# Last attention of a perceiver block: loads in 256 KB slices behind the transposes, the high halves of the probabilities transposed at once

### What is the reference?

```python
x = x + _L0_xattn_ref(_layernorm(x), ctx_4096, ...)
x = x + _L0_attn_ref(_layernorm(x), ...)
x = x + _L0_ffn_ref(_layernorm(x), ...)       # gate, up and down weights dequantised
x = x + _L1_xattn_ref(_layernorm(x), ctx_4096, Wq, Wk, Wv, Wo)
x = x + _L1_attn_ref(_layernorm(x), ...)      # a gated feed-forward and a series
x = x + _L1_ffn_ref(_layernorm(x), ...)

def _L1_xattn_ref(latents, context, Wq, Wk, Wv, Wo):      # 8 x 32 latents, 8 x 512 context rows
    hidden_states = jnp.concatenate([context, latents], axis=1)
    q = latents @ Wq                                      # 32 heads of 128
    k, v = hidden_states @ Wk, hidden_states @ Wv         # 4 heads of 128, each for 8 query heads
    attn = softmax(q k^T / sqrt(128))                     # over 544 positions
    return (attn @ v).reshape(b, q_len, 4096) @ Wo
```

### Which lines change?

Context slices and panel slices of 256 KB are issued one at a time, one an item, behind the transposes of that item, each as soon as its part of the landing buffer is free. The high half of the probabilities is transposed as soon as ScalarE has written it, with semaphores of its own, and ScalarE and VectorE each wait for the half whose buffer they overwrite. The value tails are issued by ScalarE. TensorE waits for a quarter of a context's split instead of all of it, and for the query remainders that an operation needs. Panels are split at other items, some from item 15 on, the last at 61 instead of 62, and their halves lie at other places. In the first feed-forward the scaling and splitting of the down weights move to later tiles.

```diff
-PARTS_AT = (0, 0, 1, 2, 2, 3, 4, 5, 5, 7, 8, 8)
-DOWN_SPLIT_AT = {2: 0, 5: 1, 7: 2, 10: 3}
+PARTS_AT = (0, 0, 1, 2, 2, 3, 6, 6, 7, 8, 8, 9)
+DOWN_SPLIT_AT = {5: 0, 7: 1, 9: 2, 11: 3}
...
-CONTEXT_AT = {4: 5, 13: 6, 23: 7}
-VALUES_AT = {9: 3, 17: 4, 25: 5, 33: 6, 41: 7}
-LOAD_PANEL_AT = {5: 0, 34: 1, 40: 3, 43: 2, 48: 4, 54: 5, 56: 6, 58: 7}
-PANEL_AT = dict(enumerate((33, 35, 37, 39, 41, 43, 45, 47, 50, 51, 52, 53, 53, 54, 54, 55,
-                           55, 56, 56, 57, 57, 58, 58, 59, 59, 60, 60, 60, 61, 61, 62, 62)))
+VALUES_AT = {9: 3, 17: 4, 26: 5, 33: 6, 41: 7}
+CONTEXT_FROM = {4: 0, 5: 4, 6: 13, 7: 26}
+PANEL_FROM = (8, 22, 33, 38, 43, 47, 51, 55)
+PANEL_LAND = ((2, 64), (2, 128), (0, 304), (2, 192), (1, 304), (0, 368), (2, 256), (1, 368))
+PANEL_AFTER = {1: 0, 3: 1, 5: 2, 6: 3, 7: 4}
+PANEL_AT = dict(enumerate((15, 17, 19, 21, 31, 33, 34, 35, 45, 45, 46, 46, 47, 47, 48, 48,
+                           49, 50, 50, 51, 52, 53, 53, 54, 56, 56, 57, 57, 60, 60, 61, 61)))
...
             def transposes(n):
                 p, r = n // 2, n % 2
                 cols = slice(r * P, (r + 1) * P)
+                sp.wait_ge(p_hi, n + 1)
+                if p >= 2:
+                    sp.wait_ge(pv_ready, p - 1)
+                sp.dma_start_transpose(pT_hi[p % 2][:, :, cols], p_half[r][:, 0:CTX]).then_inc(pT_hi_in[r], 16)
                 sp.wait_ge(p_lo, n + 1)
                 sp.wait_ge(p_dup, n + 1)
-                if p >= 2:
-                    sp.wait_ge(pv_ready, p - 1)
-                sp.dma_start_transpose(pT_hi[p % 2][:, :, cols], p_half[r][:, 0:CTX]).then_inc(pT_in[n % 4], 16)
-                sp.dma_start_transpose(pT_lo[p % 2][:, :, cols], p_rest[r]).then_inc(pT_in[n % 4], 16)
+                sp.dma_start_transpose(pT_lo[p % 2][:, :, cols], p_rest[r]).then_inc(pT_lo_in[r], 16)
+            def context_slice(b, k):
+                if b == RING + 1:
+                    sp.wait_ge(lo_done, KT * (CSEQ[b] - 1))
+                else:
+                    sp.wait_ge(lo_done, KT * CSEQ[b - 2] + k + 1)
+                u = land_of(CSEQ[b])
+                load(land[u][:, k], cT_v[:, b, k], land_in[u])
+            def panel_slice(c, k):
+                if c == 0:
+                    sp.wait_ge(qp_ready, 2 * NPANEL)
+                elif c in PANEL_AFTER:
+                    sp.wait_ge(panel_split, KT * PANEL_AFTER[c] + k + 1)
+                else:
+                    sp.wait_ge(lo_done, KT * CSEQ[5 + c // 2] + k + 1)
+                u = PANEL_LAND[c][0]
+                load(land[u][:, k], wo_v[:, c, k], land_in[u])
...
             for n in range(B * NITEM - 1):
                 transposes(n + 1)
-                if n in CONTEXT_AT:
-                    load_context(CONTEXT_AT[n])
-                if n in VALUES_AT:
-                    load_values(VALUES_AT[n])
-                if n in LOAD_PANEL_AT:
...
-                    load_panel(c)
+                for b, start in CONTEXT_FROM.items():
+                    if start <= n < start + KT:
+                        context_slice(b, n - start)
+                for c, start in enumerate(PANEL_FROM):
+                    if start <= n < start + KT:
+                        panel_slice(c, n - start)
...
# ScalarE: the high half waits for its own transpose
                 if n >= 2:
-                    wait_transposed(act, n - 2)
+                    wait_hi_transposed(act, n - 2)
...
             exp_of(1, 1)
+            prob_hi(0)
             queries(NPANEL - 3)
-            prob_hi(0)
...
                 if n + 2 < B * NITEM:
                     exp_of(n + 2, r)
+                if n in VALUES_AT:
+                    fetch_values(VALUES_AT[n])
...
# VectorE
-            queries(NPANEL - 3)
...
             def prob_lo(n):
                 r = n % 2
                 dve.wait_ge(p_hi, n + 1)
+                if n >= 2:
+                    wait_lo_transposed(dve, n - 2)
...
+            for i in range(2):
+                query_half(NPANEL - 3, i, 6 + i)
             prob_lo(0)
+            split_lo_of(QSEQ[NPANEL - 1], range(KT))
...
# TensorE
-                    if half >= 3:
-                        pe.wait_ge(qp_lo, 2 * (NPANEL - 2) + half - 2)
+                    pe.wait_ge(qp_lo, 2 * (NPANEL - 2) + half - (2 if half >= 3 else 3))
...
-                if u % NITEM == 0 and k == 0:
-                    pe.wait_ge(lo_done, KT * (CSEQ[u // NITEM] + 1))
+                if u % NITEM == 0:
+                    pe.wait_ge(lo_done, KT * CSEQ[u // NITEM] + k + 1)
...
-                    if NPANEL - 2 <= n + 2 < NPANEL:
+                    if n + 2 < NPANEL:
                         pe.wait_ge(qp_lo, 2 * (n + 3))
...
             queries(NPANEL - 3)
-            pe.wait_ge(qp_lo, 2 * (NPANEL - 2))
```

More of the change, by code:

```diff
@@ L252, in program @@
         land = [at(kb, KT, 512) for kb in (187, 195, 4)]
-        wo_at = [(16, 20), (32, 36), (80, 84), (104, 108), (112, 116), (88, 92), (24, 40), (96, 100)]
+        wo_at = [(16, 32), (20, 36), (104, 108), (24, 40), (88, 92), (80, 84), (112, 116), (96, 100)]
         wo_hi = [at(kb, KT, 512, dtype=F16) for kb, _ in wo_at]
@@ L369, in program @@
         p_dup = sem("p_dup")
-        pT_in = [sem(f"pT_in{i}") for i in range(4)]
+        pT_hi_in = [sem(f"pT_hi_in{i}") for i in range(2)]
+        pT_lo_in = [sem(f"pT_lo_in{i}") for i in range(2)]
         wv0_in = sem("wv0_in")
@@ L451, in unit_bank, with wait_hi_transposed, wait_lo_transposed, latent_values @@
             return fill_bank(u - EARLY + LATE_Q)
-        def wait_transposed(engine, n):
-            engine.wait_ge(pT_in[n % 4], 32 * (n // 4 + 1))
+        def wait_hi_transposed(engine, n):
+            engine.wait_ge(pT_hi_in[n % 2], 16 * (n // 2 + 1))
+        def wait_lo_transposed(engine, n):
+            engine.wait_ge(pT_lo_in[n % 2], 16 * (n // 2 + 1))
         def panel_chunks(n):
             return [chunk for chunk, at_item in PANEL_AT.items() if at_item == n]
+        cT_v = dram["ctxT"].rearrange("b (t p) n -> p b t n", p=P)
+        def latent_values(engine, b):
+            rows = slice(S * (b % 4), S * (b % 4) + S)
+            for part, half in enumerate((vl_hi, vl_hi, vl_lo)):
+                engine.dma_start(vb[b % RING][part * S:(part + 1) * S], half[rows, b // 4]).then_inc(vb_in[b % RING], 16)
         block = ctx.enter_context(nc.Block())
@@ L467, in load @@
                 sp.dma_start(dst, src).then_inc(signal, 16)
-            cT_v = dram["ctxT"].rearrange("b (t p) n -> p b t n", p=P)
             wq_v = dram["wq"].rearrange("(t p) (c n) -> p c t n", p=P, c=NPANEL)
-            wo_v = dram["wo"].rearrange("(c t p) n -> p c t n", p=P, c=NPANEL)
             def load_landing(seq, src):
                 load(land[land_of(seq)], src, land_in[land_of(seq)])
[L476 to L479, removed]
             load(x, dram["x"].rearrange("(t p) n -> p t n", p=P), x_in)
@@ L521, in _ @@
                     for b in range(RING):
[L522 to L538, removed]
+                        latent_values(sp, b)
+            sp.wait_ge(lo_done, KT * (CSEQ[RING] - 1))
+            load_landing(CSEQ[RING], cT_v[:, RING])
             def transposes(n):
@@ L543, in transposes @@
                 cols = slice(r * P, (r + 1) * P)
+                sp.wait_ge(p_hi, n + 1)
+                if p >= 2:
+                    sp.wait_ge(pv_ready, p - 1)
+                sp.dma_start_transpose(pT_hi[p % 2][:, :, cols], p_half[r][:, 0:CTX]).then_inc(pT_hi_in[r], 16)
                 sp.wait_ge(p_lo, n + 1)
                 sp.wait_ge(p_dup, n + 1)
-                if p >= 2:
-                    sp.wait_ge(pv_ready, p - 1)
-                sp.dma_start_transpose(pT_hi[p % 2][:, :, cols], p_half[r][:, 0:CTX]).then_inc(pT_in[n % 4], 16)
-                sp.dma_start_transpose(pT_lo[p % 2][:, :, cols], p_rest[r]).then_inc(pT_in[n % 4], 16)
+                sp.dma_start_transpose(pT_lo[p % 2][:, :, cols], p_rest[r]).then_inc(pT_lo_in[r], 16)
+            wo_v = dram["wo"].rearrange("(c t p) n -> p c t n", p=P, c=NPANEL)
+            def context_slice(b, k):
[14 more added lines that the diff above has]
+                load(land[u][:, k], wo_v[:, c, k], land_in[u])
             sp.wait_ge(pad_ready, 2)
@@ L570, in _ @@
             load(fg, dram["ffn_gate"].rearrange("(t p) n -> p t n", p=P), w5_in[1])
-            wait_transposed(sp, B * NITEM - 2)
-            wait_transposed(sp, B * NITEM - 1)
+            for n in (B * NITEM - 2, B * NITEM - 1):
+                wait_hi_transposed(sp, n)
+                wait_lo_transposed(sp, n)
             for i, name in enumerate(("up_w", "gate_w")):
@@ L685, in tail_twice @@
                 pool.wait_ge(p_hi, n + 1)
+                if n >= 2:
+                    wait_lo_transposed(pool, n - 2)
                 pool.tensor_copy(p_rest[r][:, KVL:KVL + 2 * S].rearrange("p (a s) -> p a s", a=2),
@@ L721, in split_hi_of @@
                 if 0 in chunks:
-                    act.wait_ge(land_in[u], 16 * (seq // 2 + 1))
```

(25 more changed lines are left out.)

### Where does the old version spend its time?

The page is one execution under the profiler, slowest core; times in us unless marked ns, Lnnn a source line. Parts: engine busy times, 40 slices in busy tenths (PEclk is TensorE's granted clock), DMA queues, the critical chain, the costliest instruction groups (busy, mean ns, idle before and its releaser), DMA issues.

```text
span 560.2 us, 10799 instructions
## 1 busy us (share of the span) xinstructions
PE 521.7 (93%) x4264; PEld 316.1 (56%) x4264; DVE 382.9 (68%) x735; ACT 316.9 (57%) x603; POOL 124.5 (22%) x288
## 2 busy tenths in 40 slices
PE   4779989979999999879999999999999969999997
PEld 4337854545554688755545555555455535589453
DVE  4766788777795457676657667767668873896224
ACT  3871865746573556576657666767668762635100
POOL 1330150357553000212221122111212210400000
PEclk9889999979999999999999999999999999999999
DMA  7999111002002236658484575487784978490001
GB/s 264 387 390 347 48 30 48 2 8 70 4 2 75 76 102 222 183 84 227 92 160 88 82 164 85 90 152 162 162 165 85 230 144 311 172 379 12 1 0 37
DMA packets 106033, 74.83 MB, mean 134 GB/s; under 512 B 79904, under 2 KB 83232, under 8 KB 105856
## 3 DMA queue, kind: packets, MB, share of 16 engines
q1 hardware_dynamic: 105408, 74.15, 49.3%
q10 hardware_dynamic: 576, 0.01, 0.1%
HBM read 53.95 MB, written 0.52 MB: 97 GB/s over the span
## 4 chain that ended last, share of the span: by engine, by line
PE 62%; DVE 15%; DMA 9%; SPq 5%; ACT 5%; POOL 2%; issue 2%; ACTq 0%; DVEq 0%; POOLq 0%
PE ps L1590 17%; PE ps L1592 16%; PE ps L1591 16%; DMA mem<-mem 7%; PE ps L1764 4%; SPq L548 3%; DVE mem L1126 2%; DMA mem<-in_ctxT 2%; DVE mem L1405 2%; PE ps L1989 2%; SPq L467 1%; PE ps L1638 1%; PE ps L2008 1%; SPq L549 1%; ACT mem L769 1%
## 5 line engine op out<-in xcount | busy, mean ns | idle before, releaser
L1590 PE MATMUL ps<-mem 128*128 128x512 f16 (+5 forms) x880 | 270.8, 317 | 16.1 <-DVE mem L1126 5.3
L1591 PE MATMUL ps<-mem 128*128 128x512 f16 (+5 forms) x880 | 276.6, 317 | 0.0
L1592 PE MATMUL ps<-mem 128*128 128x512 f16 (+5 forms) x880 | 269.8, 317 | 0.0
L1590 PEld LDWEIGHTS ps<-mem 128*128 128x128 f16 (+2 forms) x880 | 86.1, 98 | 77.2 <-issue 10.7
L1592 PEld LDWEIGHTS ps<-mem 128*128 128x128 f16 (+2 forms) x880 | 86.1, 98 | 56.0 <-issue 1.1
L1591 PEld LDWEIGHTS ps<-mem 128*128 128x128 f16 (+2 forms) x880 | 85.1, 98 | 52.4 <-issue 1.8
L1388 DVE TENSOR_REDUCE mem<-ps 128x1 f32<-128x544 f32 x64 | 46.0, 720 | 43.4 <-PE ps L1592 43.1
L974 ACT ACTIVATE mem<-mem 128x544 f16<-128x544 f32 x64 | 47.6, 745 | 36.5 <-DMA mem<-mem 29.4
L1405 DVE SCALAR_TENSOR_TENSOR mem<-mem 128x544 f16<-128x544 f32 x64 | 51.1, 799 | 21.6 <-ACT mem L974 21.3
L964 ACT ACTIVATE mem<-ps,mem 128x544 f32<-128x544 f32 x64 | 45.2, 706 | 14.0 <-POOL mem L673 13.8
L744 ACT ACTIVATE mem<-ps 128x512 f16<-128x512 f32 x64 | 38.0, 593 | 26.3 <-PE ps L1592 26.1
(11 more groups left out here) (173 smaller groups left out, 595.6 us busy)
## 6 DMA issues: line engine op xcount, KB each, us to landing
mem<-in_wo SPq DMA_DIRECT2D x9, 1024.0 KB, 5.9
mem<-in_ctxT SPq DMA_DIRECT2D x8, 1024.0 KB, 6.4
mem<-in_wq SPq DMA_DIRECT2D x8, 1024.0 KB, 5.4
mem<-in_ctx SPq DMA_DIRECT2D x7, 1024.0 KB, 14.5
mem<-in_ffn_gate SPq DMA_DIRECT2D x1, 2496.0 KB, 8.7
mem<-in_ffn_up SPq DMA_DIRECT2D x1, 2496.0 KB, 13.0
mem<-in_ffn_down SPq DMA_DIRECT2D x1, 2304.0 KB, 9.3
mem<-in_wq SPq DMA_DIRECT2D x1, 2048.0 KB, 15.6
```

The source lines that it names most:

```text
L1590: pe.matmul(dst, l_hi, r_hi, start=first, stop=False)
L1591: pe.matmul(dst, l_hi, r_lo, start=False, stop=False)
L1592: return pe.matmul(dst, l_lo, r_hi, start=False, stop=last)
```

### How long did it take before?

| what | before |
|---|---|
| median of 3 runs | 561.57 us (559.94 to 561.87) |
| the profiled execution: time, span | 562.41 us, 560.2 us |
| granted TensorE clock, mean | 0.988 of full speed |
| busy: TensorE, VectorE, ScalarE, GpSimd | 93%, 68%, 57%, 22% of the span |
| stretch of the last attention read here | 222 to 482 us |
| stretch of the first feed-forward read here | 95 to 182 us |

### What happened to the run time?

New time over old: 0.9861, so faster.

The changed kernel takes 552.84 us (median of 4 runs, 551.93 to 556.13), against 561.56 before: a ratio of 0.9861 with a 95% interval of 0.9817 to 0.9906. It is faster by 8.7 us, or 1.4%, which is clear of the interval.

A forecast was written before the change was run, and what follows sets the result against it. TensorE sets the pace, so gains are at most its 12.4 us of attention waits plus 4.3 us in the first feed-forward. Terms sum to 11.5 us, less 2.5 us, from 561.56 to 552.5 us, range 546.5 to 560.

The forecast's parts named there:

- The entrance: Start of the last attention: finer waits and a moved split give back about 3 of TensorE's 4.1 us.
- The panel splits: End of the attention: panels split by item 61 and loaded earlier save 4 of TensorE's 4.7 us.
- The transposes: Attention: TensorE's six waits, 3.6 us, shrink by 2 through early high halves and no 1 MB ahead of transposes.
- The first feed-forward: Down-weight splits move to tiles 5 to 11, where down products fill TensorE, saving about 2.5 of 4.3 us.
- What was taken off: 2.5 us deducted for more issues on SP's in-order queue, value loads issued by ScalarE, and later splits competing with VectorE's sums.
- The third item: Later splits competing with VectorE's sums, one of three costs that share the 2.5 us deduction.
- the loads move up with the last transposes: End of the attention: next-stage loads follow the last transposes, so they move up and the gain there should survive.
- The rival: Attention: slices in SP's queue delay transposes, TensorE idles some 0.3 us more in most of 32 pairs, about 566 us; slower 0.08.

### Why was the prediction right, and which of its steps failed?

The forecast was 552.5 us and the kernel takes 552.84. It added up TensorE's waits in the last attention and in the first feed-forward, said how much of each the change would remove, 11.5 us in all, and took 2.5 us off. The place and the bound were right: from the normalisation ahead of the attention to the one behind it the time fell by 10.6 us, and TensorE's idle time by 10.4 us, from 13.1 to 2.7. The terms were not right one by one, and their errors cancelled.

**The main cause.** The transposes of the probabilities no longer hold up the loop that makes the next ones. ScalarE's wait for them fell from 29.4 to 2.3 us, the last transposes were issued 11.7 us sooner after the normalisation ahead of the attention (the stretch to the next stage's load behind them: 285.8 to 274.1 us), and TensorE's waits in the attention fell from 12.4 to 0.4 us. Two parts of the change do this, and each covers for most of the other. With the early high halves put back to late ones alone the stretch took 278.7 us, TensorE idled 7.0 us and the kernel took 557.0; with 1 MB transfers put back alone (and panels split late enough for them) 276.0, 4.7 and 552.3; with both put back 290.0, 14.5 and 568.1. A transpose may be late because it was issued late or because 1 MB stood in front of it (5.03 us to land against a median of 2.6); the loop has room for most of one of these, not for both.

**The entrance: 3 of 4.1 us.** The forecast was that finer waits at the attention's start give back this much. Right in direction. Put back alone the old entrance cost 1.7 us of the stretch; TensorE waited for the query remainders again, and 0.7 instead of 2.5 us for the context's split.

**The panel splits: 4 of 4.7 us, "with every panel split by item 61 and loaded earlier".** The waits went, and the reason given holds for less than half of them. With the last four panels split at the old items 1.9 of the 4.7 us came back, and the stretch stayed at 273.8 us. More, 5.4 us, came back only with 1 MB transfers and late high halves besides: a split stands in ScalarE's and VectorE's order behind the probabilities, and these stood behind the transposes. Splitting panels early has a price of its own: with 1 MB transfers ScalarE waited 16.3 us for panels not yet landed and the kernel took 560.0 us. The slices are what makes the early splits harmless.

**The transposes: 2 of 3.6 us.** This is the mis-sized term. All 3.6 us went, and so did waits that the profile puts down to panel splits but that late transposes had caused: with both causes put back TensorE waited 7.4 us for transposes and 5.4 for splits. ScalarE's row, one engine further back, shows that cause, but not its size: its wait for transposes was 12.8 us with late high halves alone, where TensorE idled only 4.3 us more.

**The first feed-forward: 2.5 of 4.3 us gained.** This step failed. TensorE's wait for VectorE's sums there went from 4.3 to 5.1 us and the stretch from 81.6 to 83.8. The wait of 4.0 us behind a split of down weights did go. The step overlooked VectorE's collisions with GpSimd, which moved and did not shrink: a VectorE addition of two SBUF tensors took 4.07 us beside GpSimd's run of operations and 0.41 us without it, and the twelve additions took 13.4 us in all before and 13.8 after. Two new waits, 2.5 and 2.3 us, stand behind two of them. With the old tables the kernel took 552.1 us, so the price is at most small; about 2 us at like clock, from single executions.

**What was taken off, 2.5 us, for more issues on SP's queue, ScalarE's issues and later splits competing with VectorE's sums.** In the attention nothing of it showed: TensorE waited 0.4 us there. The third item showed in the feed-forward, where a split of 1.75 us stands between a collision and the sums that TensorE waited 2.3 us for. What else was given back came behind the attention, 1.2 us: TensorE finished earlier than the next stage's weights could be loaded and split, and waited 1.70 us for them. The forecast that the loads move up with the last transposes and the gain survives was right in the main: the gate weights' load still went out right behind the last transpose, and 10.6 of the 11.8 us arrived.

**The rival, a slice's wait in SP's order that holds up transposes,** did not happen: TensorE waited for no transpose, and ScalarE 2.3 us.

So the sum by profile: 11.8 us gained in the attention, 1.2 given back behind it, 2.3 lost in the first feed-forward, and 1.8 gained ahead of that stage, where the change does nothing; in the kernel before, six products with 512 columns ran at the lower clock there (one every 0.43 us instead of 0.22, from 17.9 us on). That makes the 10.1 us between the two profiled executions; the medians differ by 8.7. Where the change acts the forecast had 9.0 us from the attention, 2.5 from the feed-forward and 2.5 taken off; the traces show 10.6 gained, about 2 lost, and little to take off. That both come to about 9 is luck.

### What carries over to other kernels?

The idle time of the engine that sets the pace bounds what a change can give (13.1 us here, of which 10.4 came), but the engine that a wait is put down to need not be its cause: more than half of the 4.7 us for panel splits hung on transposes that ScalarE waited for, one engine further back. Look there, and at what the next stage's first load waits for. Two causes of one lateness are tested by undoing both: each alone cost 1.9 and 4.7 us of the stretch, both together 15.9, some 1.6 of them by a lower clock. Large loads that share a queue with short transfers on a loop were worth cutting into slices here, and a split is worth moving forward only if its data is there.

### What did the runs show of the hardware?

The granted clock of one stretch differs between executions of identical code and identical waits. In the first feed-forward the changed kernel, and the kernel with late panel splits, which is the same up to there, both waited 5.1 us in all. The first fence is the changed kernel, the second the other: a product of the same shape, each after an idle of 2.25 us, and the stretch around it (busy us of each engine, granted clock, DMA share, GB/s).

```profile
161.06 3.43 PE L1791 MATMUL ps<-mem 32*88 32x256 f16 x64 [2.26 <-DVE mem L1337]
...
92.00:175.00 83.00, 76.88 (x999) 43.19 (x998) 65.08 (x94) 47.66 (x102) 44.96 (x49) 0.96 0.07 22
```

```profile
159.62 1.95 PE L1791 MATMUL ps<-mem 32*88 32x256 f16 x64 [2.25 <-DVE mem L1337]
...
92.00:172.00 80.00, 73.77 (x999) 41.18 (x998) 64.89 (x93) 47.64 (x102) 44.85 (x49) 1.00 0.08 23
```

After the same idle the 64 products took 3.43 us in one, at the lower level (1.2 GHz) for most of them, and 1.95 us in the other, at 2.4 GHz throughout. The stretch took 83.8 against 80.9 us. Three microseconds of 550 thus hang on something that the code does not set, and no run here shows what; most of the single parts here are worth no more.
